# Moving the elu of the next-to-last pair of row tiles from among the first experts to the end of attention

### Which function is being tuned?

```
x = x + elu(softmax(where(adj > 0, q @ k.T / sqrt(d), -9e15)) @ v)   # q, k, v of layernorm(x)
t = layernorm(x)
x = x + t + sum over 8 experts of combine[:, e] * (gelu(t @ w1[e] + b1[e]) @ w2[e] + b2[e])   # top 2 of 8
x = x + elu(graph attention with leaky relu scores)      # second layer
x = x + top-2-of-8 experts with relu
```

### Which lines change?

The elu of pair 6 (the pair next to last) is issued on ScalarE behind the copy of its product and in front of the first gelu; its additions are issued on VectorE in the last turn of the attention loop, behind the cutting of the gates and in front of the statistics of group 1. Among the first experts only pair 7 remains.

```diff
@@ attention_dve
                     if n == max(EARLY_STEPS):
                         gate_cut_dve(dve, 0)
+                    if n == TILES - 1:
+                        elu_dve(dve, A, TILES // PAIR - 2, 0)
                     if n == EARLY_STATS:
                         norm_stats(dve, pre, i, 0, (A.s["x_done"], PAIR))
@@ attention_act
             out_act(act, A, pairs - 2, 0)
+            elu_act(act, A, pairs - 2, 0)
             for e in range(3):
                 fire_act(act, 0, e)
@@ experts
         LATE_ELU_AT = 1
-        LATE_PAIRS = (TILES // PAIR - 2, TILES // PAIR - 1)
+        LATE_PAIRS = (TILES // PAIR - 1,)
```

### What does the profiler show before the change?

The page is one execution under the profiler, slowest core; times in us unless marked ns, Lnnn a source line. Parts: engine busy times, 40 slices in busy tenths (PEclk is TensorE's granted clock), DMA queues, the critical chain, the costliest instruction groups (busy, mean ns, idle before and its releaser), DMA issues. The chain is left out here.

```text
span 260.6 us, 4866 instructions; the slowest of 8 cores (259.5 to 260.6 us)
## 1 busy us (share of the span) xinstructions
PE 234.2 (90%) x1579; PEld 160.1 (61%) x1579; DVE 198.2 (76%) x620; ACT 154.0 (59%) x265; POOL 123.1 (47%) x168
## 2 busy tenths in 40 slices
PE   1899789999999998999989979869979999899795
PEld 1656547787777775877767534334533534696595
DVE  1988999889989999998867368886598376746543
ACT  1456676667686885757676665635634736763451
POOL 2799999776566897562011501591391050210100
PEclk9999999999999999999999999999999999999999
DMA  6974675364444413930000000000000000000000
GB/s 166 268 241 165 241 209 161 148 239 163 161 163 161 161 52 128 317 153 1 3 0 3 1 0 0 3 0 0 1 4 0 1 0 3 1 3 0 0 3 20
DMA packets 6798, 21.78 MB, mean 84 GB/s; under 512 B 1491, under 2 KB 4214, under 8 KB 4470
## 3 DMA queue, kind: packets, MB, share of 16 engines
q1 hardware_dynamic: 6624, 21.28, 24.5%
q10 hardware_dynamic: 150, 0.20, 0.4%
HBM read 21.35 MB, written 0.13 MB: 82 GB/s over the span
## 5 line engine op out<-in xcount | busy, mean ns | idle before, releaser
L453 POOL TENSOR_SCALAR mask_slot<-slotA 128x256 bf16<-128x256 int32 x56 | 65.1, 1162 | 22.2 <-DVE mx L499 19.1
L540 ACT ACTIVATE pT<-bank 128x512 f16<-128x512 f32 x64 | 38.1, 598 | 30.6 <-PE bank L522 30.3
L562 PE MATMUL bank<-pT,v 128*128 128x256 f16 x384 | 51.4, 273 | 0.0
L535 DVE TENSOR_TENSOR pT<-bank,pT 128x512 f16<-128x512 f32 x64 | 42.9, 685 | 9.0 <-ACT pT L540 8.0
L478 PE MATMUL bank<-xT,tT 128*128 128x512 f16 x192 | 44.1, 379 | 0.5 <-DVE tT L391 0.5
L522 PE MATMUL bank<-ident,z 128*128 128x128 f32 x256 | 38.4, 274 | 4.8 <-DVE pT L535 4.0
L562 PEld LDWEIGHTS bank<-pT,v 128*128 128x128 f16 x384 | 37.5, 98 | 3.8
L833 PE MATMUL bank<-hid_ring,w2a 128*128 128x512 f32 x64 | 33.6, 606 | 3.5 <-DVE hid_ring L822 3.3
L522 PEld LDWEIGHTS bank<-ident,z 128*128 128x128 f32 x256 | 29.7, 140 | 10.8 <-issue 6.0
L499 DVE CUSTOM_DVE_ANT_0 z<-bank,mask_slot 128x512 f32<-128x512 f32 x56 | 35.2, 684 | 0.6
L808 ACT ACTIVATE hid_ring<-bank,b1a 128x512 f32<-128x512 f32 x32 | 21.9, 689 | 18.0 <-PE bank L801 17.4
(11 more groups left out here) (220 smaller groups left out, 377.7 us busy)
## 6 DMA issues: line engine op xcount, KB each, us to landing
slotA<-in_adj SPq DMA_DIRECT2D x16, 1024.0 KB, 6.3
x<-in_x SPq DMA_DIRECT2D x4, 256.0 KB, 5.3
w1b_raw<-in_w1b SPq DMA_DIRECT2D x1, 1024.0 KB, 10.1
w2b<-in_w2b SPq DMA_DIRECT2D x1, 1024.0 KB, 12.1
raw<-in_w1a SPq DMA_DIRECT2D x1, 512.0 KB, 7.4
w2a<-in_w2a SPq DMA_DIRECT2D x1, 512.0 KB, 7.2
raw<-in_wqkv ACTq DMA_DIRECT2D x1, 192.0 KB, 4.6
out<-x SPq DMA_DIRECT2D x1, 128.0 KB, 1.9
```

Source lines behind the costliest of these rows:

```text
L453: return eng.tensor_scalar(mask_of(n)[:, cols], adj_slot[:, n % ADJ_RING, cols], 0.0, MASKED, ALU.is_le, ALU.mult)
L535: eng.tensor_tensor(pT16[:, u // 2, keys, 1, rows], src, pT16[:, u // 2, keys, 0, rows], ALU.subtract).then_inc(A.s[f"spilled{q % 2}"], 1)
L540: eng.activation(pT16[:, u // 2, keys, 0, rows], src, ACT.Copy).then_inc(A.s["spilled_hi"], 1)
L562: mm = pe.matmul(bank[6 + w][:, 0:PAIR * P], v16[:, j, s, :], pT16[:, w, j, t, :], start=j == 0 and n == 0, stop=j == TILES - 1 and n == 2)
```

### What were the times without the change?

| what | value |
|---|---|
| time before, median of 3 runs | 262.42 us (262.40 to 264.08) |
| the profiled execution, its own time and its span | 262.39 us, 260.6 us |
| busy share of the span: TensorE, VectorE, ScalarE, GpSimd | 90%, 76%, 59%, 47% |
| starts of a pair's four elu activations in the loop, and of what follows | 133.72, 133.97, 134.22, 134.48; 134.73 us |
| a gelu (L808), mean | 689 ns |
| granted TensorE clock in the 40 slices of the page | 9 tenths or more in all |

### Did it help?

Run time stayed within half a per cent, down by 0.41%.

The changed kernel takes 261.42 us (median of 14 runs) against 262.41 us before, measured beside it (14 runs). The ratio is 0.9959, 95% interval 0.9942 to 0.9975: 1.1 us less, interval 0.7 to 1.5 us; the two medians lie 1.0 us apart. The ratios leave out the few runs in which the cores of a die show a lower granted clock and take much longer (here one of the 14 before, 289.07 us); the medians count every run. The profiled execution of after took 260.95 us; its cores span 258.2 to 259.2 us, at granted clocks of 0.993 to 1.0. Core 5 is shown, as in the rows of before; its span is 259.0 us.

A forecast was written before the change was run, and what follows sets the result against it. No engine was taken as full; ScalarE's and VectorE's order decides what TensorE gets. Late block 1.0 less stall 0.55, plus VectorE's 0.80, gave about 1.25 us; 1.1 us was kept: 261.3 us, range 260.5 to 262.5 us.

The forecast's parts named there:

- 1.25 us at the fourth product: Fourth expert's second-layer product, at 154.94 us before: it can start about 1.25 us earlier.
- ScalarE's four activations leave the late block, and no table load goes: ScalarE before group 1's transposes: four of eight late elu activations leave, 1.0 us; the switch to Exp and back stays.
- The four activations that now come early push the first gelu back, and TensorE loses about 0.55 us in front of the third hidden product: Third hidden product, at 142.06 us before: waits for the first gelu's bank until about 142.6, costing TensorE about 0.55 us.
- So 1.0 less 0.55, about 0.45 us, at the transposes of group 1: Transposes at 150.72 us: gain of the shorter late block minus the early stall, about 0.45 us.
- VectorE's 0.80 us add to it: VectorE before the weighing at 154.21 us: the additions starting at 153.41 are gone, 0.80 us less work.
- TensorE's own order would just let the product start that early: Second-layer product at 154.94 us: TensorE's own work would just let it start about 1.25 us earlier.
- Most of it reaches the end: Experts after that product: one chain of TensorE, VectorE and GpSimd, no absolute time; 1.1 us kept at the end.
- The chance that slack in the first group of experts hides the gain and only the stall stays: First expert group: slack swallows the late gain, the 0.55 us stall stays, about 263.0 us; no separate chance given.
- The early additions shift only work that has room: VectorE after the gate's cut: early additions, about 0.8 us, shift only statistics and GpSimd work that have room.

The follow-up runs named there:

- ScalarE's half of the change alone: Against the kernel before: pair 6's four elu activations in front of the first gelu, both pairs' VectorE additions still late; ratio 0.9987, interval 0.9967 to 1.0006.

### Why was the prediction right?

The forecast was 261.3 us, 1.1 us less; measured were 261.42 us and a ratio of 0.9959, which is 1.1 us less. The main cause of the outcome is VectorE's queue. In the kernel before, VectorE added the elus of two pairs to x before it weighed the hidden rows for the second product of the fourth expert ("the fourth product" below), and TensorE stood waiting for that, by the bracket 0.71 us. With only VectorE's additions of one pair taken out of there, and ScalarE's order as before, that product came 0.81 us earlier and the transposes in front of the second layer's experts 0.85 us earlier (both counted, as all distances here, from the transposes of pair 6, just ahead of the change). With ScalarE's half of the change alone they came 0.33 and 0.36 us earlier. The whole change gave 1.13 and 1.15 us.

That the forecast met the measured gain so closely is in part luck. Its working came to 1.25 us at the fourth product, where 1.13 us were measured, chiefly since it priced too low the stall that the earlier activations make in front of the third expert's hidden product; and it kept back 0.15 us for losses further on, which did not come. The two errors cancel.

- **ScalarE's four activations leave the late block, and no table load goes: right.** The late block went from eight activations to four, kept its 1.28 us load and became 1.05 us shorter. The transposes of group 1, which waited 1.08 us for its last Exp, have no wait in the bracket now; but they still start 0.14 us behind the end of that Exp, as before, and 0.2 us later behind the product in front of them than TensorE needs, so ScalarE still ends last there.
- **The four activations that now come early push the first gelu back, and TensorE loses about 0.55 us in front of the third hidden product: right in kind, too small.** It lost 0.71 us. The sum had the table load start at about 140.6, the first gelu end at 142.6, and the product start that moment in place of 142.06. Measured, with 0.40 us added to bring the trace of after to the same clock, the load started at 140.69, since it waits for the end of the last Exp, the gelu ended at 142.68, and the product started at 142.77: about 0.1 us each for the load's later start and for the way from the gelu to TensorE, which was not counted at all. With the third hidden product put behind a further quarter of the last pair's values product, where the gelu is long done, all 0.71 us came back.
- **So 1.0 less 0.55, about 0.45 us, at the transposes of group 1: mis-sized for the same reason.** It was 0.34 us: 1.05 for the shorter late block less 0.71.
- **VectorE's 0.80 us add to it: right.** The step from ScalarE's half alone to the whole change moved the fourth product by 0.80 us (15.55 to 14.75 us behind the transposes of pair 6).
- **TensorE's own order would just let the product start that early: right.** The fourth product now starts 0.29 us behind the product that spreads its gates (153.12 to 153.41; 0.22 us where nothing holds it, 151.09 to 151.31), and its weighing ends at 153.35, so VectorE still ends last, by a few hundredths.
- **Most of it reaches the end: right, all of it did.** The 1.13 us were 1.15 us some 87 us later. The chance that slack in the first group of experts hides the gain and only the stall stays was not borne out by any core.
- **The early additions shift only work that has room: right.** With them in front, the statistics of group 1 start 2.76 us behind the transposes of pair 6 in place of 1.97 without them (ScalarE's half alone), and the transposes of group 1 stand at 11.32 us in place of 11.33.

On the table load, the Trainium skill says in "ScalarE: Activation LUTs", section "What ACT_TABLE_LOAD costs", that a switch to another set costs about 1283 ns for the load and about 1380 ns more of draining. The trace agrees with the first (1.28 us) and not with the second: the load began 0.01 us after the end of the last early Exp (140.28 to 140.29) and the first gelu 0.02 us after the load's end (141.57 to 141.59). What draining there is showed only as the lost overlap of two neighbouring activations: the load started 0.39 us behind the start of that Exp, where the next activation starts 0.25 us behind.

### What carries over to other kernels?

When a job moves between stages, price it on each engine's queue by itself: here four ScalarE activations and two VectorE additions moved together, and the additions gave 0.80 of the 1.13 us that the stage gained. What moves ahead is paid for where it lands; look for the first instruction behind it that another engine waits for (here one gelu, 0.71 us), and give that other engine independent work in front of the wait. Where a kernel's runs spread by 1 us, compare distances between instructions in the traces, from a common start just ahead of the change: they settled shares of 0.3 us which the times could not.

### What did the runs show of the hardware?

The idle time that a timeline shows in brackets understates what a wait costs on TensorE, since it is counted from the modelled end of the matmul in front, and the next one can start before that end. Two rows of TensorE before:

```profile
139.44 2.78 PE L562 MATMUL bank<-pT,v 128*128 128x256 f16 x24
...
153.86 0.38 PE L815 MATMUL bank<-gate_rows,pick 96*128 96x512 f16 x1
```

The 24 matmuls, 2.78 us in the record from 139.44 on, are followed at 142.06 by the next without a gap, so they hold TensorE for 2.62 us; after, the next came 3.34 us behind (139.03 to 142.37): 0.72 us of waiting with 0.56 in the bracket. In the same way the bracket of 0.71 us in front of the fourth product stands for a wait of 0.86 us: the product started 1.08 us behind the spread at 153.86, where without a wait it is 0.22 us (151.09 to 151.31 in the trace after). Taking two of VectorE's additions away gave 0.81 us, and the product still stands 0.29 us behind the spread. After the change the transposes of group 1 show no bracket at all and still wait about 0.2 us for ScalarE.

Part of the spread between cores can be TensorE's clock. In the profile of the kernel with the third hidden product later, core 4 came 0.8 us later to the last transposes than the other seven (102.18 us against 101.33 to 101.36), though up to 49.3 us behind the transposes of pair 6 it agreed with them. The windows of core 4 and then of core 3 (after the stretch and its length: busy time of TensorE, of its weight load, of VectorE, ScalarE and GpSimd, then the granted clock, the DMA share and GB/s):

```profile
188.00:192.00 4.00, 2.22 (x10) 1.13 (x10) 3.96 (x12) 1.28 (x2) 3.66 (x6) 0.94 0.02 6
192.00:197.00 5.00, 5.00 (x28) 2.32 (x27) 2.99 (x12) 1.15 (x2) 2.55 (x6) 0.70 0.00 0
```

```profile
188.00:192.00 4.00, 2.70 (x21) 1.39 (x21) 3.92 (x7) 1.28 (x2) 3.63 (x5) 1.00 0.03 6
192.00:197.00 5.00, 4.96 (x28) 2.34 (x24) 3.68 (x15) 2.19 (x4) 2.50 (x5) 1.00 0.00 0
```

From 192 to 197 us core 4 had a mean granted clock of 0.70, that is, part of the stretch at the lower level of 1.2 GHz; core 3 had 1.00. The two matmuls of the experts' second product at 191.36 on core 4 took 1.93 us, the same two at 190.78 on core 3 1.13 us. In front of them TensorE had stood 1.30 us by the bracket, on both cores. Why only one of them dropped is open.
